# Splitting q and k into parts in the routed block instead of the first block, a gathered flag for the tail rows, and another order of heads

## The chip, the cores and the metric

The kernel runs on one core of a Trainium2 chip. The metric is the device time of one execution in microseconds (us). TensorE multiplies matrices, VectorE, ScalarE and GpSimd work on tiles in SBUF (the first two also on PSUM, into which TensorE writes), and SyncE issues the DMAs. The profile calls them PE, DVE, ACT, POOL and SP; PEld is TensorE's loading of weights.

## The reference

In short, with the code cut: the input is one sequence of 2048 tokens of 128 numbers. The changed part is layer 0's attention and its routed branch, which both start from it:

```python
qkv = (x @ w_qkv).reshape(Bx, Sx, H, 3 * HD)           # 16 heads of 8
attn = relu(q @ k.T / sqrt(HD)); attn /= sum + 1e-6    # layer 0's attention
...
weights = (x @ router_w)[..., 0] + router_b[0]         # x: normalized tokens
topv, topi = jax.lax.top_k(weights, k)                 # k = 256
sel_idx = jnp.sort(topi[:, :k - 1], axis=1)            # 255 tokens
m_sel = m[sel_idx][:, sel_idx]                         # mask of 512 x 512, indices clamped
q = rope(heads(hn @ wq), pos_sel); kk = rope(heads(hn @ wk), pos_sel)
o = softmax(q @ kk.T / sqrt(hd) + m_sel) @ v @ wo
proc = (x1 + gelu(rmsnorm(x1, ln2) @ w1) @ w2) * w_sel # x1 = x_sel + o
out = zeros.at[sel_idx].set(proc) + x * (1 - sel_mask) # scattered back
```

The mask and the positions have 512 rows; a selected token beyond row 511 (a tail row) uses the last one. After layer 0 come a gated MLP with integer weights and a second attention of 16 heads of 64.

## The kernel before

The program is written by hand: each stage is a block in which every engine has its own list of instructions, and semaphores order them across engines. All engines meet at the end of a block. The blocks run in this order: `prepare` (L79), `routed0` (L708), `attention0` (L432), `between` and `attention1`.

`prepare` normalizes the tokens, makes the router's weight of each as a row and as a column, and counts for each token how many weights are larger. VectorE compares in 16 tiles (L258 for the first `ON_ACT` of them, whose count ScalarE forms at L295; L261 with the count in the same instruction for the others). GpSimd finds equal weights, 16 comparisons at L198 and one `affine_select` at L202, and TensorE sums both up in 136 pairs of small matmuls (L353, L355) once `equal_found` is 2. The block also projects q, k and v. q and k are kept as two parts, a high one of reduced precision (ScalarE, L287) and the rest (VectorE's `low`, L252), four chunks of 512 columns each; SyncE stores the four pieces of 1 MB to DRAM (L166) and waits for them.

`routed0` ranks the tokens, makes a one-hot matrix (L877) and gathers the selected tokens with it on TensorE (L1062) into `xs` (L884). Then come RMS norm (L889 to L901), transposes of `hn` (L1094), projections, rotation (L927, L931), and the selected mask: `mask_columns` (L1073) and `mask_slots` (L1135), whose last row of the mask takes the sum of all tail rows, added by GpSimd (L865 to L868) and over partitions by TensorE (L1080). The 16 heads go in four groups: TensorE's `score` of a group (L1129), VectorE's masking with a minimum (L950) for each of two halves of the rows, ScalarE's exponentials (L1035), TensorE's transposes (L1160), copies out of PSUM (`take_probs`, L946 on VectorE and L1028 on ScalarE), and `weigh` (L1169). The sums are inverted (L974) and spread to the columns (`share`, L1043), `oT` is scaled (L979), and the MLP and the scatter follow. `place` (L1087) transposes the one-hot matrix for the scatter at free moments.

SyncE also loads the rows of layer 0's attention in `routed0`: a group of four heads needs four DMAs for q and one for k (`load_rows`, L359), each row copied to several partitions. Groups 0 and 1 are loaded there, groups 2 and 3 at the start of `attention0`. `attention0` runs 16 turns, the first four of which wait for one group of rows each.

## Time and profile before

| | us |
|---|---|
| median of three runs | 1404.8 (1402.68 to 1405.77) |
| profiled execution | 1403.8, with a span of 1401.9 |
| `prepare` | 0 to 44 |
| `routed0` | 44 to 116.6 |
| `attention0` | 116.6 to 446 |
| TensorE busy over the span | 1309.4 (93%) |
| VectorE, ScalarE, GpSimd busy | 1012.3, 750.4, 692.1 |

The span runs from the first to the last instruction of one profiled execution. Busy time of an engine leaves out its waits. A row in order of time gives the start, the length, the engine, the line, the operation with output and input, the count, and in brackets how long the engine was idle before and what ended it. "Issue" as what ended it means that nothing the profile shows was waited for.

### The profile page before, as it was taken

The numbers are of one execution on the slowest core, as the hardware profiler recorded it, in microseconds if no ns is written. First come the engines' busy times: TensorE is split into PE (matmuls) and PEld (weight loads), VectorE is DVE, ScalarE is ACT, GpSimd is POOL, SyncE is SP. The second block draws the span as 40 slices with busy tenths as digits, with TensorE's granted clock in tenths as the row PEclk, the third lists the DMA queues.
The fourth block names the chain that finished last, engine by engine and source line by source line (L and its number), as shares of the span: only waits on it lengthen the run. The fifth ranks groups of instructions, "written<-read, shape, count | busy, mean of one in ns | idle before, by whom it ended". The sixth has DMA issues, their size and how long they took to land.

```text
span 1401.9 us, 25496 instructions
## 1 busy us (share of the span) xinstructions
PE 1309.4 (93%) x9902; PEld 672.0 (48%) x9902; DVE 1012.3 (72%) x1497; ACT 750.4 (54%) x1204; POOL 692.1 (49%) x527
## 2 busy tenths in 40 slices
PE   5778999999999987999999999999999999999897
PEld 3653222222222245555555555555555555555554
DVE  7666888888888865766766666766666666766768
ACT  5375777877777774434444344444344344444343
POOL 4401150100101010568777677777677677777671
PEclk9899999999999999999999999999999999999999
DMA  3411410000000000000000000000000000000000
GB/s 107 154 73 57 130 24 1 2 1 2 1 1 1 2 1 1 1 1 1 1 1 1 1 1 1 1 1 1 1 0 1 1 1 1 1 1 1 1 16 16
DMA packets 18165, 21.50 MB, mean 15 GB/s; under 512 B 7784, under 2 KB 15872, under 8 KB 16512
## 3 DMA queue, kind: packets, MB, share of 16 engines
q1 hardware_dynamic: 18048, 19.88, 4.5%
q8 instruction: 81, 1.33, 0.4%
q14 instruction: 36, 0.29, 0.1%
HBM read 14.63 MB, written 5.24 MB: 14 GB/s over the span
## 4 chain that ended last, share of the span: by engine, by line
PE 43%; DVE 11%; ACT 3%; issue 1%; POOL 1%; DVEq 0%; POOLq 0%; ACTq 0%
PE psum L1822 13%; PE psum L1800 12%; DVE part_max L1964 4%; PE psum L1743 4%; DVE inv L1985 4%; PE psum L1803 3%; ACT prob L1907 2%; PE psum L1781 2%; PE psum L1730 2%; PE psum L1769 2%; PE psum L1721 1%; DVE z L1988 1%; PE psum L1723 1%; PE psum L1722 1%; PE psum L1748 1%
## 5 line engine op out<-in xcount | busy, mean ns | idle before, releaser
L1710 POOL TENSOR_TENSOR acc<-acc,prob 128x1024 f32<-128x1024 f32 (+3 forms) x250 | 492.8, 1971 | 87.4 <-ACT prob L1907 57.6
L1907 ACT ACTIVATE prob<-psum 128x1024 f32<-128x1024 f32 (+1 forms) x320 | 283.6, 898 | 352.9 <-PE psum L1803 345.7
L1964 DVE TENSOR_REDUCE part_max<-psum 128x2 f32<-128x1024 f32 (+2 forms) x320 | 336.8, 1064 | 168.8 <-PE psum L1743 84.3
L696 DVE TENSOR_SCALAR w<-psum 128x512 f32<-128x512 f32 x472 | 305.2, 686 | 57.2 <-PE psum L553 43.2
L647 ACT ACTIVATE w<-psum 128x512 f32<-128x512 f32 x552 | 293.7, 600 | 84.5 <-PE psum L553 84.2
L573 PE MATMUL psum<-w,v_cols 128*32 128x512 f32 x2048 | 273.6, 607 | 0.0
L1822 PE MATMUL psum<-prob,v_pair 128*64 128x512 f32 (+3 forms) x1280 | 250.2, 532 | 0.7 <-POOL prob L1678 0.7
L1800 PE MATMUL psum<-q_hi,k_hi 64*128 64x512 f32 (+3 forms) x640 | 138.5, 429 | 31.0 <-DVE part_max L1964 21.2
L1822 PEld LDWEIGHTS psum<-prob,v_pair 128*64 128x64 f32 x1280 | 87.4, 137 | 145.2 <-issue 134.2
L1743 PE MATMUL psum<-k_hi,q_hi 64*128 64x512 f32 (+3 forms) x640 | 131.9, 409 | 6.1 <-DVE part_max L1964 4.5
L1800 PE MATMUL psum<-q_lo,k_hi 64*128 64x512 f32 (+3 forms) x640 | 118.8, 367 | 0.0
L1800 PE MATMUL psum<-q_hi,k_lo 64*128 64x512 f32 (+3 forms) x640 | 118.7, 367 | 0.0
L1803 PE MATMUL psum<-max_rows,ones_r 64*128 64x512 f32 (+3 forms) x640 | 118.6, 366 | 0.0
L1985 DVE RECIPROCAL inv<-psum 128x512 f32<-128x512 f32 x31 | 103.9, 3353 | 16.6 <-PE psum L1769 16.6
L553 PEld LDWEIGHTS psum<-q_rows,k_rows 32*128 32x128 f32 x768 | 40.0, 181 | 153.8 <-ACT w L647 146.3
L397 POOL TENSOR_SCALAR xa<-xa,rstd_j,shift_j 128x128 f32<-128x128 f32 x16 | 7.0, 453 | 208.1 <-DVE shift_j L389 208.1
L1678 POOL TENSOR_SCALAR_AFFINE_SELECT prob<-prob 128x256 f32<-128x256 f32 x128 | 53.5, 425 | 110.9 <-ACT prob L1907 109.9
L553 PE MATMUL psum<-q_rows,k_rows 32*128 32x512 f32 x768 | 101.2, 493 | 0.1
L1800 PEld LDWEIGHTS psum<-q_hi,k_hi 64*128 64x128 f32 x640 | 61.0, 187 | 78.9 <-DVE part_max L1964 48.3
L1743 PEld LDWEIGHTS psum<-k_hi,q_hi 64*128 64x128 f32 x640 | 60.9, 186 | 77.1 <-issue 40.8
L1706 POOL TENSOR_TENSOR acc<-prob 128x1024 f32<-128x1024 f32 x23 | 54.8, 2384 | 42.3 <-ACT prob L1907 40.5
L573 PEld LDWEIGHTS psum<-w,v_cols 128*32 128x32 f32 x2048 | 40.6, 108 | 63.6 <-ACT w L647 53.3
(303 smaller groups left out, 1404.7 us busy)
## 6 DMA issues: line engine op xcount, KB each, us to landing
q_rows<-q_dram SPq DMA_DIRECT2D x12, 256.0 KB
...
```

The costliest lines, as they stand in the source:

```text
L553: last = nc.tensor.matmul(pair_bank[n % RING][i], k_rows[group][rows, kt * P:(kt + 1) * P], q_rows[group][rows, qc * C:(qc + 1) * C], star ...
L573: last = nc.tensor.matmul(out_bank[turn % 2][h * VW:(h + 1) * VW, :], v_cols[group][:, kt, h, :], w[:, s % WR, h, :], start=(kt == 0), sto ...
L647: nc.scalar.activation(w[:, s % WR, 2 * m + i, :], pair_bank[n % RING][i], ACT.Relu)\
L696: nc.vector.tensor_scalar(w[:, s % WR, 2 * m + 1, :], pair_bank[n % RING][1], 0.0, None, ALU.max)\
L1710: nc.gpsimd.tensor_tensor(sums, sums, prob[:, s % PR, :, q0:C], ALU.add).then_inc(summed, 1)
L1743: last = nc.tensor.matmul(to[:, m, 0:n], q_hi[HALF[m], i * P:(i + 1) * P], k_hi[hp % 2][HALF[m], c * C:c * C + n], start=True, stop=not di ...
L1800: nc.tensor.matmul(to[:, m, q0:C], left[HALF[m], keys], right[HALF[m], at], start=n == 0, stop=False)
L1803: last = nc.tensor.matmul(to[:, m, q0:C], ones_r[HALF[m], :], max_rows[HALF[m], at], start=False, stop=True)
L1822: last = nc.tensor.matmul(out_bank[HALF[m], q0:C], v_pair[hp % 2][:, kt, HALF[m]], prob[:, s % PR, m, q0:C], start=kt == 0, stop=kt == (qc ...
L1907: nc.scalar.activation(prob[:, s % PR, :, q0:C], unit_both[n % RING][:, :, q0:C], ACT.Exp, scale=SCALE)\
L1964: nc.vector.tensor_reduce(part_max[:, :, i, c], unit_both[n % RING][:, :, 0:cols], AX_X, ALU.max)\
L1985: nc.vector.reciprocal(inv[:, :], side_bank).then_inc(inv_done, 1)
```

## The change

The parts of q and k are no longer made in `prepare`. There ScalarE only copies the projections, unsplit, into `sh.raw`, which is the room of `onehotT`; five comparisons instead of seven have their count on ScalarE. In `routed0` ScalarE makes the high parts of all eight chunks first of all, VectorE makes five low parts ahead of `xs` and three after `qm`, and SyncE stores them and waits for the stores before it loads the rows of groups 0 and 1.

The gathered rows get one more column, a flag that is 1 for a tail row; the sum of tails is now two matmuls with that column in place of GpSimd's additions. `row_last` comes before the copy of the turned `hn`, and six mask columns stand ahead of the transposes of `hn`.

In the heads, masking counts each half; ScalarE does the first half of the four heads of group 0 before the second; `score(1)` follows the turn of head 0; ScalarE copies head 1 and VectorE head 15. At the end of the branch the weighing comes before the first `place`, the load of ScalarE's table for the square root comes after the copy of `share`, and the square root before the last placing copy.

```diff
@@ -32,7 +32,8 @@
-XC = D + 1 + 2 * HALF0
+XF = D + 1 + 2 * HALF0
+XC = XF + 1
...
@@ -139,11 +137,9 @@
-        ON_ACT = 7
+        ON_ACT = 5
         SPREAD = C // T
         V_BANK = [1, 2, 3, 0]
-        HIGHS_AFTER = {1: range(NC, 2 * NC)}
-        LOWS_AFTER = {1: range(0, 2), 2: range(2, NC), 7: range(NC, 2 * NC)}
@@ -158,13 +154,6 @@
-            for m in range(2):
-                for n in range(PARTS):
-                    sp.wait_ge([high_done, low_done][n], NC * (m + 1))
-                    to = sh.q_dram[:, n, :] if m == 0 else sh.k_dram[:, n, :, :]
-                    sp.dma_start(to, parts[:, m, n, :].bitcast(F32)).then_inc(parts_stored, 16)
-            sp.wait_ge(parts_stored, 16 * 2 * PARTS)
@@ -190,6 +179,8 @@
+            nc.gpsimd.memset(sh.xa[:, 0:MT, XF:XC], 0.0)
+            nc.gpsimd.memset(sh.xa[:, MT:T, XF:XC], 1.0)
@@ -245,13 +236,6 @@
-            def low(n):
-                m, c = n // NC, n % NC
-                at = slice(c * C, (c + 1) * C)
-                dve.wait_ge(high_done, n + 1)
-                nc.vector.tensor_tensor(parts[:, m, 1, at], bank[4 + c], parts[:, m, 0, at].bitcast(F32),
-                                        ALU.subtract).then_inc(low_done, 1)
@@ -262,8 +246,6 @@
-                for n in LOWS_AFTER.get(t, ()):
-                    low(n)
@@ -279,15 +261,15 @@
-            nc.scalar.activation(sh.xa[:, :, D + 1:XC].rearrange("p t (two j) -> p t two j", two=2), trig[:, :, :, :], ACT.Sin)
-            def high(n):
+            nc.scalar.activation(sh.xa[:, :, D + 1:XF].rearrange("p t (two j) -> p t two j", two=2), trig[:, :, :, :], ACT.Sin)
+            def raw(n):
                 m, c = n // NC, n % NC
                 act.wait_ge(projected, n + 1)
-                nc.scalar.copy(parts[:, m, 0, c * C:(c + 1) * C], bank[4 + c]).then_inc(high_done, 1)
+                nc.scalar.copy(sh.raw[m][:, c * C:(c + 1) * C], bank[4 + c]).then_inc(raw_out, 1)
             for n in range(NC):
-                high(n)
+                raw(n)
@@ -298,8 +280,9 @@
-                for n in HIGHS_AFTER.get(t, ()):
-                    high(n)
+                if t == 1:
+                    for n in range(NC, 2 * NC):
+                        raw(n)
@@ -325,7 +308,7 @@
-                        pe.wait_ge(low_done, c + 1)
+                        pe.wait_ge(raw_out, c + 1)
@@ -344,7 +327,7 @@
-            pe.wait_ge(low_done, NC + 1)
+            pe.wait_ge(raw_out, NC + 1)
...
@@ -753,7 +736,6 @@
-        tails = sh.prob_room[:, 0:(T - MT) // 2 * SLOTS].rearrange("p (t s) -> p t s", s=SLOTS)
@@ -773,7 +755,10 @@
-        tails_added = sem("tails_added")
+        xs_taken = sem("xs_taken")
+        high_done = sem("high_done")
+        low_done = sem("low_done")
+        parts_stored = sem("parts_stored")
@@ -818,15 +803,16 @@
+        part = [[sh.x_high, sh.x_low], [sh.q_rows[1], sh.k_rows[1]]]
+        BY_ACT = [n for n in range(H) if n == 1 or (n % GH >= 2 and n < H - 1)]
+        BY_DVE = [n for n in range(H) if n not in BY_ACT]
         def probT(n):
             room = diag if n % RING < MT else mask
             return room[:, n % MT, :].rearrange("p (k q) -> p k q", k=NS)
         def head(n):
             return RES * (n % GH) + n // GH
-        def by_act(n):
-            return n % GH >= 2
@@ -837,9 +823,16 @@
-            load_rows(sp, sh, 0, sh.q_rows[0], sh.k_rows[0], sh.rows_loaded[0])
             sp.dma_start(w1, a["L0_ffn_w1"]).then_inc(mlp_loaded, 16)
             sp.dma_start(w2, a["L0_ffn_w2"].rearrange("(t p) d -> p t d", p=P)).then_inc(mlp_loaded, 16)
+            for m in range(2):
+                for n in range(PARTS):
+                    sp.wait_ge([high_done, low_done][n], NC * (m + 1))
+                    to = sh.q_dram[:, n, :] if m == 0 else sh.k_dram[:, n, :, :]
+                    sp.dma_start(to, part[m][n][:, :].bitcast(F32)).then_inc(parts_stored, 16)
+            sp.wait_ge(parts_stored, 16 * 2 * PARTS)
+            load_rows(sp, sh, 0, sh.q_rows[0], sh.k_rows[0], sh.rows_loaded[0])
@@ -861,11 +854,6 @@
-            pool.wait_ge(ranked, T)
-            link(nc.gpsimd.tensor_tensor(tails[:, :, :], onehot[:, MT:MT + 6, :], onehot[:, MT + 6:T, :], ALU.add))
-            link(nc.gpsimd.tensor_tensor(tails[:, 0:3, :], tails[:, 0:3, :], tails[:, 3:6, :], ALU.add))
-            link(nc.gpsimd.tensor_tensor(tails[:, 0, :], tails[:, 0, :], tails[:, 1, :], ALU.add))
-            nc.gpsimd.tensor_tensor(tails[:, 0, :], tails[:, 0, :], tails[:, 2, :], ALU.add).then_inc(tails_added, 1)
@@ -880,8 +868,18 @@
+            def low(n):
+                m, at = n // NC, slice(n % NC * C, (n % NC + 1) * C)
+                dve.wait_ge(high_done, n + 1)
+                nc.vector.tensor_tensor(part[m][1][:, at], sh.raw[m][:, at], part[m][0][:, at].bitcast(F32),
+                                        ALU.subtract).then_inc(low_done, 1)
+            for n in range(NC + 1):
+                low(n)
             dve.wait_ge(gathered, 1)
-            link(nc.vector.tensor_copy(xs[:, :, :], sh.psum[:, 4:4 + NS, 0:XC]))
+            nc.vector.tensor_copy(xs[:, :, :], sh.psum[:, 4:4 + NS, 0:XC]).then_inc(xs_taken, 1)
+            dve.wait_ge(xs_taken, 1)
@@ -909,19 +907,18 @@
-            take_turned(0, bank[6])
             dve.wait_ge(tail_summed, 1)
             dve.wait_ge(thr_spread, 1)
-            link(nc.vector.tensor_scalar(keep[:, :], weight, bank[7][:, 0:1], None, ALU.is_le))
             nc.vector.scalar_tensor_tensor(out=row_last[:, :], in0=bank[7][:, SLOTS:2 * SLOTS],
                                            scalar=sh.ident[:, P - 1:P], in1=onehot[:, MT - 1, :],
                                            op0=ALU.mult, op1=ALU.add).then_inc(clamped, 1)
+            take_turned(0, bank[6])
+            link(nc.vector.tensor_scalar(keep[:, :], weight, bank[7][:, 0:1], None, ALU.is_le))
             both = sh.psum[:, 4:4 + NS, 0:2 * D].rearrange("p s (n j) -> p s n j", j=HALF0)
             turned = sh.psum[:, 4:4 + NS, 0:2 * D].rearrange("p s (h two j) -> p s h two j", two=2, j=HALF0)
             sine = xs[:, :, D + 1:D + 1 + HALF0].unsqueeze(2).to_broadcast([P, NS, 4 * H, HALF0])
-            cosine = xs[:, :, D + 1 + HALF0:XC].unsqueeze(2).to_broadcast([P, NS, 4 * H, HALF0])
+            cosine = xs[:, :, D + 1 + HALF0:XF].unsqueeze(2).to_broadcast([P, NS, 4 * H, HALF0])
@@ -937,6 +934,8 @@
+            for n in range(NC + 1, 2 * NC):
+                low(n)
@@ -958,17 +957,16 @@
-                    if s == NS - 1:
-                        last.then_inc(masked, 1)
+                    last.then_inc(masked, 1)
             for n in range(H):
                 if n >= GH:
                     if n % GH == 0:
                         dve.wait_ge(scored, n // GH + 1)
-                    mask_scores(n, 0)
-                    mask_scores(n, 1).then_inc(masked, 1)
+                    for s in range(NS):
+                        mask_scores(n, s).then_inc(masked, 1)
                 if n % GH == GH - 1:
                     for m in range(n - GH + 1, n + 1):
-                        if not by_act(m):
+                        if m in BY_DVE:
@@ -1005,6 +1003,9 @@
+            for n in range(2 * NC):
+                m, at = n // NC, slice(n % NC * C, (n % NC + 1) * C)
+                nc.scalar.copy(part[m][0][:, at], sh.raw[m][:, at]).then_inc(high_done, 1)
@@ -1028,24 +1029,39 @@
-            for n in range(H + 2):
+            def exponential(n, s):
+                return nc.scalar.activation(prob[:, head(n), s, :], prob[:, head(n), s, :], ACT.Exp,
+                                            bias=top[:, head(n), s:s + 1], scale=-1.0,
+                                            accum_out=total[:, s, head(n):head(n) + 1])
+            for s in range(NS):
+                for n in range(GH):
+                    act.wait_ge(masked, s * GH + n + 1)
+                    last = exponential(n, s)
+                    if s == NS - 1:
+                        last.then_inc(exped, 1)
+            take_probs(1)
+            for n in range(GH, H + 2):
                 if n < H:
-                    act.wait_ge(masked, n + 1)
                     for s in range(NS):
-                        last = nc.scalar.activation(prob[:, head(n), s, :], prob[:, head(n), s, :], ACT.Exp,
-                                                    bias=top[:, head(n), s:s + 1], scale=-1.0,
-                                                    accum_out=total[:, s, head(n):head(n) + 1])
+                        act.wait_ge(masked, 2 * n + s + 1)
+                        last = exponential(n, s)
                     last.then_inc(exped, 1)
-                if n >= 2 and by_act(n - 2):
+                if n - 2 in BY_ACT:
                     take_probs(n - 2)
-            nc.scalar.activation(idle[:, :], sh.ones[:, 0:1], ACT.Sqrt)
             act.wait_ge(share_spread, 1)
             nc.scalar.copy(share[:, :], bank[7][:, 0:SLOTS]).then_inc(share_out, 1)
-            for u in range(NC):
+            nc.scalar.activation(idle[:, :], sh.ones[:, 0:1], ACT.Sqrt)
+            def take_placed(u):
                 act.wait_ge(placed, u + 1)
                 nc.scalar.copy(onehotT[:, 0, u * C:(u + 1) * C], bank[PLACE_BANK[u]]).then_inc(placed_by_act, 1)
+            for u in range(NC - 1):
+                take_placed(u)
             act.wait_ge(square_ready, 2)
             nc.scalar.activation(root[:, 1, :], square[:, 1, :], ACT.Sqrt).then_inc(root_done, 1)
+            take_placed(NC - 1)
@@ -1073,12 +1089,14 @@
-            for c in range(2):
-                for r in range(MT - 1):
-                    mask_columns(c, r)
-            pe.wait_ge(tails_added, 1)
-            nc.tensor.matmul(bank[7][:, SLOTS:2 * SLOTS], sh.ones[:, :], tails[:, 0, :], start=True, stop=True)\
-                .then_inc(tail_summed, 1)
+            mask_columns(0, 0)
+            pe.wait_ge(xs_taken, 1)
+            for s in range(NS):
+                last = nc.tensor.matmul(bank[7][:, SLOTS + s * P:SLOTS + (s + 1) * P],
+                                        xs[:, s, XF:XC].to_broadcast([P, P]), sh.ident[:, :], start=True, stop=True)
+            last.then_inc(tail_summed, 1)
+            for c, r in ((0, 1), (0, 2), (1, 0), (1, 1), (1, 2), (2, 0)):
+                mask_columns(c, r)
@@ -1095,7 +1113,7 @@
-            mask_columns(2, 0)
+            mask_columns(2, 1)
@@ -1105,7 +1123,7 @@
-            for c, r in ((2, 1), (2, 2), (3, 0), (3, 1), (3, 2)):
+            for c, r in ((2, 2), (3, 0), (3, 1), (3, 2)):
@@ -1122,7 +1140,7 @@
-                    pe.wait_ge(masked, GH * g)
+                    pe.wait_ge(masked, NS * GH * g)
@@ -1144,17 +1162,15 @@
-                if by_act(n):
-                    pe.wait_ge(probT_by_act, n // GH * 2 + n % GH - 1)
+                if n in BY_ACT:
+                    pe.wait_ge(probT_by_act, BY_ACT.index(n) + 1)
                 else:
-                    pe.wait_ge(probT_by_dve, n // GH * 2 + n % GH + 1)
+                    pe.wait_ge(probT_by_dve, BY_DVE.index(n) + 1)
             def turn_probs(n):
                 pe.wait_ge(exped, n + 1)
                 if n >= 3:
                     wait_probs(n - 3)
-                if n == 2:
-                    pe.wait_ge(masked, GH)
@@ -1162,8 +1178,8 @@
-                wait_probs(GH * g + 1)
-                wait_probs(GH * g + 3)
+                for r in range(GH):
+                    wait_probs(GH * g + r)
@@ -1173,25 +1189,26 @@
-                if n % GH == 1:
+                if n == 0:
+                    score(1)
+                if n % GH == 1 and n > GH:
                     if n + GH - 1 < H:
                         score(n // GH + 1)
                     if n > GH:
                         weigh(n // GH - 1)
-            for u in range(2):
-                place(u)
             pe.wait_ge(share_ready, 1)
             wait_probs(H - 3)
             for s in range(NS):
                 last = nc.tensor.transpose(bank[7][:, s * P:(s + 1) * P], hn[:, s, :], sh.ident[:, :])
             last.then_inc(share_spread, 1)
             weigh(RES - 1)
+            place(0)
             pe.wait_ge(oT_done, 1)
             for s in range(NS):
                 last = nc.tensor.matmul(bank[6][:, s * D:(s + 1) * D], oT[:, s * P:(s + 1) * P], w_att[:, 3, :],
                                         start=True, stop=True)
             last.then_inc(mixed, 1)
-            for u in range(2, NC + 3):
+            for u in range(1, NC + 3):
...
```

## Rows read from the trace of the kernel before

**Rows 1.** Busy time in a stretch: start:end, length, engines, granted clock, DMA share, GB/s.

```profile
116.60:446.00 329.40, 328.43 (x2687) 88.84 (x2688) 277.88 (x512) 256.98 (x491) 41.60 (x47) 0.99 0.08 23
```

**Rows 2.** Instructions of one line: duration ns min/median/max, first and last start, forms.

```profile
L198 POOL TENSOR_SCALAR equal<-g,xa x16: 593/604/2510, 21.7 to 35.8; 128x128 bf16<-128x128 f32 x16
L258 DVE TENSOR_SCALAR prob<-g,xa x7: 898/1140/1327, 21.5 to 30.4; 128x2048 bf16<-128x2048 f32 x1, 128x1920 bf16<-128x1920 f32 x1, 128x1792 bf16<-128x1792 f32 x1, 128x1664 bf16<-128x1664 f32 x1
L261 DVE TENSOR_SCALAR_CACHE_REDUCE prob<-g,xa x9: 339/872/1394, 31.2 to 40.5; 128x1152 bf16<-128x1152 f32 x1, 128x1024 bf16<-128x1024 f32 x1, 128x896 bf16<-128x896 f32 x1, 128x768 bf16<-128x768 f32 x1
```

**Rows 3.** Order of time, GpSimd in the first block (start, length, engine, line, operation).

```profile
28.68 1.94 POOL L198 TENSOR_SCALAR equal<-g,xa 128x128 bf16<-128x128 f32 x1
...
36.47 2.00 POOL L202 TENSOR_SCALAR_AFFINE_SELECT equal<-equal 128x2048 bf16<-128x2048 bf16 x1
```

**Rows 4.** Order of time, TensorE at the end of the first block.

```profile
38.57 0.16 PE L355 MATMUL psum<-minus_b,equal 128*128 128x1 bf16 x1 [6.70 <-issue]
...
43.62 0.19 PE L353 MATMUL psum<-one_b,prob 128*128 128x1 bf16 x1 [1.34 <-issue]
```

**Rows 5.** Waits of SyncE's queue: total us, times, longest.

```profile
SPq L81 <- DMA k_dram<-parts: 6.4, 1, 6.4
...
SPq L81 <- PEq L81: 1.8, 1, 1.8
```

**Rows 6.** Busy time in one microsecond of TensorE's counting, columns as in rows 1.

```profile
39.00:40.00 1.00, 1.00 (x43) 1.00 (x41) 1.00 (x5) 1.00 (x3) 0.00 (x0) 0.50 0.91 360
```

**Rows 7.** Order of time in the routed block, gather to transposes of qk, and a later squaring.

```profile
54.38 2.84 PE L1073 MATMUL psum<-onehot,mask 128*128 128x256 f32 x12
54.44 0.44 DVE L884 COPY xs<-psum 128x274 f32<-128x274 f32 x1 [3.45 <-PE psum L1062]
54.49 1.81 POOL L866 TENSOR_TENSOR prob<-prob 128x768 f32<-128x768 f32 x1
...
54.92 1.53 DVE L889 CUSTOM_DVE_ANT_0 hn<-xs 128x128 f32<-128x128 f32 x1
...
59.11 0.59 PE L1094 MATMUL psum<-ident,hn 128*128 128x128 f32 x2 [0.31 <-DVE hn L901]
...
63.79 0.60 PE L1115 MATMUL psum<-ident,qk 128*128 128x128 f32 x4
...
98.48 0.29 DVE L889 CUSTOM_DVE_ANT_0 hn<-x_sel 128x128 f32<-128x128 f32 x1
```

**Rows 8.** A subtraction from SBUF by its line, and VectorE's wait for the mask.

```profile
L1429 DVE TENSOR_TENSOR x_low<-xnT,x_high x4: 682/684/693, 507.1 to 532.3; 128x512 fp32r<-128x512 f32 x4
...
68.67 0.42 DVE L957 COPY mask_sel<-psum 128x255 f32<-128x255 f32 x1 [2.52 <-PE psum L1135]
```

**Rows 9.** The heads: two lines, three rows in order of time, busy time in a stretch.

```profile
L950 DVE CUSTOM_DVE_ANT_0 prob<-psum,mask_sel x32: 419/421/425, 69.9 to 90.3; 128x256 f32<-128x256 f32 x32
...
L1035 ACT ACTIVATE prob<-prob,top x32: 492/498/511, 72.6 to 93.1; 128x256 f32<-128x256 f32 x32
...
75.32 2.03 PE L1129 MATMUL psum<-kT,wo 32*128 32x256 f32 x16
...
78.20 0.51 ACT L1035 ACTIVATE prob<-prob,top 128x256 f32<-128x256 f32 x1 [1.56 <-DVE top L950]
...
81.40 1.15 PE L1129 MATMUL psum<-kT,wo 32*128 32x256 f32 x16
...
78.20:93.60 15.40, 12.64 (x129) 7.98 (x127) 11.61 (x50) 14.96 (x55) 0.00 (x0) 0.98 0.26 104
```

**Rows 10.** Order of time: a copy of probabilities, and the scaling after the heads.

```profile
74.44 0.69 DVE L946 COPY diag<-psum 128x512 f32<-128x512 f32 x1 [0.84 <-PE psum L1160]
...
96.80 0.42 DVE L979 TENSOR_TENSOR oT<-psum,share 128x256 f32<-128x256 f32 x1 [2.42 <-ACT share L1043]
```

**Rows 11.** Two bursts of row loads in attention 0, columns as in rows 1.

```profile
142.00:143.00 1.00, 1.00 (x12) 0.35 (x12) 0.85 (x3) 0.65 (x3) 0.00 (x0) 1.00 0.84 213
...
163.00:164.00 1.00, 1.00 (x16) 0.35 (x12) 0.84 (x2) 0.64 (x2) 0.00 (x0) 1.00 0.86 276
```

12 lines of the change are left out of this document (5 added, 7 removed).

## The prediction

> **What bounds the kernel now.** I read the page first: the chain of waits can be followed back only into the last part of the span, so for the early stages I went to stretches, then to waits and instructions in order of time. Attention 0 and what follows is TensorE's: from 116.6 to 446 us TensorE is busy 328.43 of 329.40 us [rows 1]. So nothing later absorbs a change: a microsecond by which the end of the routed block moves, moves the end of the kernel. The diff touches only what lies ahead of 116.6 us, so the sum is made there.
>
> The first block ends on GpSimd and then TensorE. GpSimd's 16 comparisons for `equal` take 0.60 us by the median but up to 2.51 [rows 2]; the `affine_select` behind them runs 36.47 to 38.47 [rows 3]. TensorE has then waited 6.7 us, starts counting at 38.57 and ends at 43.8, with a hole of 1.34 us just before its last matmuls [rows 4]. VectorE's last comparison ends before 40.9 [rows 2], and SyncE, after 6.4 us on the last store of parts, still waits 1.8 us for TensorE [rows 5]: neither is last.
>
> In the routed block the path changes hands: the gather (TensorE) until VectorE copies `xs` at 54.44; the norm on VectorE; TensorE's transposes of `hn` at 59.11; rotation; masks; then the heads, where ScalarE's exponentials set the pace (14.96 us busy of 15.40 between 78.2 and 93.6) [rows 7, 9].
>
> **The change part by part.** The profiled execution took 1403.8 us with a span of 1401.9 (1.9 outside it); the median of the runs is 1404.8. I put the sum on the median.
>
> *First block, eight subtractions out, five instead of seven comparisons on ScalarE.* VectorE loses eight `low` instructions and gets two comparisons in the accumulating form. The longest of that form now, 1152 columns, takes 1.39 us [rows 2]; 1408 and 1280 columns come to about 1.7 and 1.5 in proportion, in place of two of about 0.9 to 1.0. VectorE then ends near 37.3, before TensorE needs it. What counts is GpSimd. While VectorE runs the plain comparisons (7 of 0.90 to 1.33 us [rows 2]) a GpSimd instruction takes as long as two of them: the one at 28.68 takes 1.94 [rows 3]. With the accumulating form running it takes 0.60. 16 undisturbed would be 9.6; they span 21.7 to 36.4, 14.7: 5.1 us lost over about 7.7 us of plain comparisons. Five remain, in one unbroken stretch from 21.50 to about 27.1. At one GpSimd instruction for two comparisons, three are done by 27.6 and thirteen follow at a pitch of 0.58: end 35.1 instead of 36.4. Gain 1.3. Bounds: 0, if none gets through in the stretch (first one done at 27.6, fifteen more at 0.58, 36.3), and 1.9, if four do.
>
> The Trainium skill ("SBUF — State Buffer", Who interferes with whom) says that the port pair that the two engines share is held for a whole instruction and that the other engine blocks fully; read strictly that is the bound of 0. The row at 28.68 fits with a blocked engine, but GpSimd did get through between VectorE's instructions.
>
> *The hole of 1.34 us.* TensorE waits there for nothing that the profile shows [rows 4]. What is special is that three microseconds earlier the DMA engines are 0.91 busy with the stores of the parts [rows 6]; I read it as a late refill of instructions behind the stores. The change moves the stores out of this block. Bounds 0 and 1.34; I take 1.3, as no other hole of its kind stands in this stretch.
>
> The Trainium skill ("Runtime: NRT & Kernel Launch", Instruction fetch mechanics) says that refills come in 256-instruction blocks and are hidden by the pace of issue. By that rule the hole would not be the stores' and would stay.
>
> Sum for the first block: 2.6 us earlier (bounds 0 and 3.2).
>
> *Routed block, up to the norm.* ScalarE's eight copies are off the path: ScalarE does nothing else before the square root. VectorE's five `low` stand between the rank work (done at 54.44 − 3.45 = 50.99 [rows 7]) and `xs` at 54.44. The same instruction elsewhere (128x512, both inputs in SBUF) takes 0.684, a pitch of about 0.6 [rows 8]: five make 3.1 of 3.45, so they are hidden; at 0.684 each it is 3.42, still nothing; without the cover 3.1 us. One more column in 137 in the gather costs at most 0.1. The DMA queue: the stores wait behind the mask and weights, and nothing that is needed soon is behind them (row loads: below).
>
> *Tails by GpSimd out.* Its additions run beside the norm, and VectorE's first squaring takes 1.53 at 54.92, as long as GpSimd's addition at 54.49 (to 56.30) lasts; the same instruction later takes 0.29 [rows 7]. So VectorE gets at least 1.2 us, some 1.6 with a second, smaller delay. But TensorE now has its queue in another order: after `xs` (54.9) the tail sum, 0.6, and six mask columns. Twelve such matmuls took 2.84 [rows 7], so the `hn` transposes start at 58.0 (with overlap) to 58.4 instead of 59.11: TensorE, not VectorE, is late next. Gain 0.9 (0 to 1.1). One mask column fewer then stands after the projections: the `qk` transposes, which began at 63.79 [rows 7], stood behind five of them. One is two matmuls, 0.48; their other input is the rotation, which can't be far behind, so I take 0.3 (0 to 0.48). `row_last` moves ahead of `take_turned` and fits into the transposes. Sum 1.2.
>
> *Three more `low` after `qm`.* VectorE waits 2.52 there until 68.67 [rows 8]; three at 0.6 make 1.9: hidden, 0.6 to spare. Without the cover 1.9.
>
> *Heads.* The first scores are masked from 69.9, the first exponential starts only at 72.6, when both halves of a head are there [rows 9]. Now the four of the first half run from about 70.35 to 72.4, and the second half from 72.6 to 74.6; before, all eight ran to 76.6. TensorE turns head 0 at 73.2 and does score(1) from 73.9 instead of 75.32; that takes 1.15, or 2.03 as at 75.32 [rows 9]. Then ScalarE, which now takes head 1 itself (about 0.57), starts head 4 at 76.3, or at 77.4 with the long score, instead of 78.20. I take 1.8 (0.8 to 1.9). After that 0.44 us of ScalarE's idle time between 78.2 and 93.6 can go, as an exponential waits for half a head: I take 0.3 (0 to 0.44). Sum 2.1.
>
> *The end of the heads.* VectorE now copies the last head's probabilities (0.69 [rows 10]) before it inverts the sums, and the shares and the last weighing follow that. Before, the share was held by ScalarE's table load until 96.8, and `oT` started at 96.80 [rows 10]. With exponentials ending at 93.6: turn done 94.4, copy 95.1, inverse and spread 95.8, TensorE's shares 96.3, weighing 97.3, `oT` 97.4. A loss of 0.6 (0.3 to 0.9, the upper with a placing copy ahead of the square root). The table load itself now lies beside this.
>
> *Row loads.* The last `low` ends near 63.5 on the new clock; the store takes 6.4 [rows 5], so the loads of group 0 start at about 71 to 73, not 49. From the burst of group 3's loads at 142 to the next at 163 [rows 11] a group takes 21 us: groups land at 94, 115, 136, 157. Attention wants them at 111.4 and then every 20.6 us (329.4/16 [rows 1]): 111, 132, 153, 173. Hidden, 16 us to spare; cost 0.
>
> Sum: −2.6 + 0.1 − 1.2 − 2.1 + 0.6 = −5.2 us: 1399.6 us.
>
> **The rivals.** (1) The first block gives nothing: GpSimd is shut out for the whole stretch and the hole stays. For it: one long stretch replaces three; the hole shows no cause. Against: the instruction at 28.68 came through. Then −2.6: 1402.2. (2) The heads give nothing: score(1) runs at its slow 2.03 and the tail costs 0.9. Then 0.8 gained and 0.9 lost there: −3.6: 1401.2. Against: TensorE's idle stretch before score(1) is shorter now. (3) Slower: the row loads become the bound, TensorE waiting at a turn of attention 0. It decides from 25 us a group on ((173 − 73)/4); at 28 group 3 lands at 185, 12 late: 1411.6. For it: all four now stand in one chain behind a store. Against: 21 us measured.
>
> **How the numbers follow.** Forecast 0.58 (its own range 1398.0 to 1401.0), rival 1 0.17, rival 2 0.13, rival 3 0.06, others 0.06 spread about no change. About 0.2%, 2.8 us, is what a measurement can tell from none. Faster, below 1402.0: the forecast, rival 2, and a third of rival 1 by its scatter: 0.75. Within: most of rival 1 and the rest: 0.18. Slower: 0.07. The range 1396.8 to 1403.6 holds the forecast with its gains at their upper bounds (3.2 + 1.6 + 2.3 less 0.2, 1397.9) and a scatter of 1.1 below it, and rivals 1 and 2 with as much above.
>
> **What would show it.** GpSimd's last comparison at 35.1, TensorE's counting at 37.3 without a hole, the second block at 41.4 instead of 44.1; the squaring at 0.29; head 4's first exponential 1.8 us nearer the first mask; `oT` 0.6 later behind the last exponential; attention's first matmul at 111.4 with no wait on rows. Wrong would be a `low` that ends after the gather, or a wait for rows at a turn.

## The result, and the profile after

The changed kernel takes 1402.0 us (median of 20 runs, 1397.1 to 1404.8); the kernel before, on the same chip, 1404.2 us (20 runs, 1402.3 to 1407.5). By the medians that is 2.2 us faster. The ratio, which goes by the means (1401.6 and 1404.6), is 0.9979, with a 95% interval of 0.9969 to 0.9989. On a second chip, 12 runs against 17, it is 0.9984 (0.9972 to 0.9997). The forecast was 1399.6 us, 5.2 less than the median then known. The time lies within the range (1396.8 to 1403.6). The interval puts it clear of no change, and it stands right at the 1402.0 below which the prediction counted a time as faster.

The profiled execution of the changed kernel took 1399.64 us with a span of 1397.6, and in it nearly all of the 5.2 us is there, up to attention. The same landmarks, first in the trace of the kernel before (those that the rows ahead of the prediction don't hold), then in the changed one, in order of time:

```profile
21.50 1.29 DVE L258 TENSOR_SCALAR prob<-g,xa 128x2048 bf16<-128x2048 f32 x1
...
44.13 0.18 DVE L874 TENSOR_TENSOR rank<-counts,before 128x16 f32<-128x16 f32 x1 [3.24 <-PEq L81]
...
45.28 1.06 PE L1062 MATMUL psum<-xa,onehot 128*128 128x137 f32 x3 [1.45 <-DVE onehot L877]
...
116.63 0.73 PE L553 MATMUL psum<-x_high,x_low 32*128 32x512 f32 x6 [2.12 <-PEq L711]
```

```profile
20.89 1.28 DVE L242 TENSOR_SCALAR prob<-g,xa 128x2048 bf16<-128x2048 f32 x1
...
34.61 2.00 POOL L193 TENSOR_SCALAR_AFFINE_SELECT equal<-equal 128x2048 bf16<-128x2048 bf16 x1
...
36.72 0.16 PE L338 MATMUL psum<-minus_b,equal 128*128 128x1 bf16 x1 [5.45 <-issue]
...
40.78 0.18 DVE L862 TENSOR_TENSOR rank<-counts,before 128x16 f32<-128x16 f32 x1 [3.94 <-PEq L82]
...
41.93 5.29 PE L1078 MATMUL psum<-xa,onehot 128*128 128x138 f32 x22 [1.45 <-DVE onehot L865]
...
52.19 0.45 DVE L881 COPY xs<-psum 128x276 f32<-128x276 f32 x1 [1.53 <-PE psum L1078]
52.67 0.29 DVE L887 CUSTOM_DVE_ANT_0 hn<-xs 128x128 f32<-128x128 f32 x1
...
55.84 0.38 PE L1112 MATMUL psum<-ident,hn 128*128 128x128 f32 x2
...
60.11 0.33 PE L1133 MATMUL psum<-ident,qk 128*128 128x128 f32 x1
...
72.47 0.51 ACT L1033 ACTIVATE prob<-prob,top 128x256 f32<-128x256 f32 x1
...
88.18 0.69 DVE L945 COPY mask<-psum 128x512 f32<-128x512 f32 x1 [1.76 <-PE psum L1176]
...
91.09 0.42 DVE L977 TENSOR_TENSOR oT<-psum,share 128x256 f32<-128x256 f32 x1 [1.63 <-PE psum L1185]
...
110.92 0.50 PE L536 MATMUL psum<-x_high,x_low 32*128 32x512 f32 x4 [2.12 <-PEq L694]
```

Read from the first comparison (it happened to come 0.61 us earlier in this execution; over all traces it lies between 20.1 and 21.7 us, so that is not the change's), each stage stands like this; the times of before are in rows 7, 9 and 10 and in the first fence:

| landmark, us behind the first comparison | before | after | this stage | forecast |
|---|---|---|---|---|
| VectorE's rank (first block done) | 22.63 | 19.89 | −2.74 | −2.6 |
| `xs` copied (gather done) | 32.94 | 31.30 | +1.10 | +0.1 |
| transposes of `hn` | 37.61 | 34.95 | −1.02 | −0.9 |
| transposes of `qk` | 42.29 | 39.22 | −0.41 | −0.3 |
| first exponential of head 4 | 56.70 | 51.58 | −2.05 | −1.8 |
| `oT` | 75.30 | 70.20 | +0.02 | −0.3 + 0.6 |
| first matmul of attention 0 | 95.13 | 90.03 | 0 | 0 |

The last column sums to −5.2, the one beside it to −5.10. With the earlier loads attention starts 5.71 us earlier, and the span ends 4.3 us earlier (1397.6 for 1401.9). (This is one trace of each kernel; further ones, in the section on the prediction, change what two of the rows say.) So 1.4 us were lost behind the first matmul of attention in this execution, and the median says that it is more as a rule. The stretch in which it goes is visible in the busy time by stretch (columns as in [rows 1]; the third number from the end is the granted clock: 0.50 is 1.2 GHz, 1.00 is 2.4). First before, then after:

```profile
118.00:120.00 2.00, 1.80 (x10) 0.77 (x14) 2.00 (x4) 2.00 (x5) 2.00 (x5) 0.95 0.06 25
120.00:123.00 3.00, 3.00 (x20) 0.49 (x12) 1.62 (x4) 1.12 (x3) 2.37 (x4) 0.50 0.92 276
123.00:124.00 1.00, 1.00 (x12) 0.19 (x4) 0.51 (x1) 0.31 (x1) 0.00 (x0) 0.89 0.94 205
```

```profile
110.00:112.00 2.00, 0.72 (x6) 0.32 (x6) 0.55 (x1) 1.17 (x3) 1.12 (x1) 0.95 0.12 49
112.00:118.00 6.00, 5.71 (x26) 1.64 (x26) 4.22 (x8) 3.90 (x8) 4.65 (x9) 0.50 0.23 81
118.00:119.00 1.00, 1.00 (x8) 0.19 (x4) 0.20 (x1) 0.00 (x1) 0.00 (x0) 0.69 1.00 418
```

Both kernels start attention behind a hole of TensorE of 2.12 us, and in both the clock falls to half soon after: for about 3.4 us before, for about 6.8 us after. Yet no wait tells of it. In all of attention 0, from 110 to 440 us, TensorE waits for two things only (total us, times, longest):

```profile
PE psum L536 <- PEq L694: 2.1, 1, 2.1
PE psum L536 <- DVE w L679: 0.6, 1, 0.6
```

and over attention 0 it is as busy as before, 328.62 us of 329.40 against 328.43 in [rows 1]:

```profile
110.90:440.30 329.40, 328.62 (x2672) 89.34 (x2676) 276.29 (x510) 256.08 (x489) 41.56 (x47) 0.99 0.08 25
```

A busy share can't show the loss: a matmul at half clock is busy too, only longer.

### The profile page after: what moved, and what is told of

The parts are those of the page before. It is cut to its first block, busy times and chain, and to the rows that moved or that the text cites. A ratio compares the mean times of both kernels' runs of the same rounds, so it can differ in the third digit from the quotient of the medians.

```text
span 1397.6 us, 25505 instructions
## 1 busy us (share of the span) xinstructions
PE 1311.2 (94%) x9904; PEld 673.7 (48%) x9904; DVE 1010.6 (72%) x1499; ACT 751.9 (54%) x1208; POOL 684.6 (49%) x525
## 4 chain that ended last, share of the span: by engine, by line
PE 43%; DVE 11%; ACT 3%; issue 1%; POOL 1%; DVEq 0%; POOLq 0%; ACTq 0%
PE psum L1839 13%; PE psum L1817 12%; DVE part_max L1981 4%; PE psum L1760 4%; DVE inv L2002 4%; PE psum L1820 3%; ACT prob L1924 3%; PE psum L1798 2%; PE psum L1747 2%; PE psum L1786 2%; PE psum L1738 1%; DVE z L2005 1%; PE psum L1740 1%; PE psum L1739 1%; PE psum L1765 1%
```

## The experiments

Two numbers are used for all of them. **Attention's start** is the first matmul of attention 0 behind the first comparison of VectorE (90.03 above). **Lost clock** is, over stretches of 2 us, length times one less the granted clock: 3.4 us at half clock are 1.7 us lost. From attention's start it is counted up to 1380 us, as each of these traces has one more half-clock stretch behind that, at its end.

**The changed kernel again.** 

> The changed kernel, unchanged, beside the kernel before, to get the granted clock of every run of both. Theory A (the clock takes part of the gain back): up to the first matmul of attention the changed kernel is ahead by 5.7 us in its profile, and what is lost later is lost in stretches in which TensorE's granted clock stands at half. Then time goes with the mean granted clock in both kernels, by about 0.65 us for each thousandth (the changed kernel's 20 runs so far: 1397.1 to 1398.7 at 0.987 to 0.988, 1404.1 to 1404.8 at 0.979 to 0.980), and at one and the same clock the changed kernel is 4.5 to 6 us faster; the kernel before has on average the higher clock, by 0.003 to 0.006. Rival B (something in the attention itself takes 3 us back, the row loads for instance): at the same clock the changed kernel is only about 2 us faster, and the mean clocks of the two are the same to 0.001.

Measured, 12 runs beside 17 of the kernel before: 1402.71 against 1405.07 us in the mean. Time does follow the mean granted clock, by 0.75 us a thousandth here and 0.79 before. A straight line through each kernel's runs gives, at a mean clock of 0.983, 1401.8 and 1405.2: 3.3 us apart, which is neither A's 4.5 to 6 nor B's 2. The mean clocks are 0.9818 and 0.9831, so again neither. A was wrong in its measure: the mean over the span also counts the half-clock stretches ahead of attention, which reach the time only where TensorE is the late engine. In the traces 8.5 to 10.3 us of clock are lost ahead of 100 us in the kernel before (three traces), 5.1 to 6.8 in the changed one and its variants (but for the one with the stores put back, whose first block is 5 us longer). At the same mean the changed kernel has therefore lost more from attention's start on, where TensorE is the late engine. Attention's start was 89.96 in this trace.

**The hole ahead of attention filled.** 

> Behind the last scatter of the routed block TensorE multiplies two more 128x512 f32 tiles whose result nobody reads, while VectorE and ScalarE finish the block (TensorE stands idle there from 108.80 to 110.92 in the profile of the changed kernel, and 1 us after that its granted clock falls to half for 6.4 us). Theory A: with this hole filled the clock stays at full in the first 10 us of attention; half a clock over 6.4 us is up to 3.2 us of TensorE's work, so the first turn's end comes 1 to 3 us earlier after attention's first matmul than in the changed kernel (28.4 us there), and the median of the runs falls by 1 to 2.5 us against the changed kernel on the same chip. Rival C (the clock falls at attention's start whatever TensorE did in these 2 us, because of the thin stretch behind it, busy 0.64 and 0.71 there): the half-clock stretch stays as it is, the time too, within 0.5 us.

```diff
                 if t % TC == TC - 1:
                     last.then_inc(scattered, 1)
+            for n in range(2):
+                nc.tensor.matmul(bank[4], sh.ident[:, :], onehotT[:, 0, 0:C], start=True, stop=True)
```

Measured: mean 1397.28 us over 6 runs, against 1402.71 without; ratio to the kernel before 0.9942 (0.9923 to 0.9962). Attention's start stayed (89.87). TensorE in order of time, then its stretches at attention's start:

```profile
107.87 1.88 PE L1243 MATMUL psum<-onehotT,ident 128*128 128x512 f32 x4
110.15 0.73 PE L536 MATMUL psum<-x_high,x_low 32*128 32x512 f32 x6 [0.40 <-PEq L694]
```

```profile
112.00:114.00 2.00, 1.80 (x13) 0.58 (x12) 2.00 (x4) 1.85 (x4) 2.00 (x5) 1.00 0.14 57
114.00:118.00 4.00, 4.00 (x28) 0.97 (x24) 2.00 (x4) 1.45 (x3) 1.88 (x3) 0.57 0.43 141
```

The hole is 0.40 us instead of 2.12, and the half-clock stretch about 3.4 instead of 6.8 us. Work that nobody reads made the kernel faster, so rival C falls. A isn't borne out as it stands either: its full clock over the first 10 us did not come in this trace, and the gain, 5.4 us, is more than twice what A allowed (1 to 2.5): the mean clock rose to 0.988, by more than this one stretch holds.

**The same in the kernel before.** 

> The kernel before with the same two unread multiplications behind its last scatter. With them the changed kernel went from a mean of 1402.7 us (12 runs) to 1397.3 (6 runs). Theory A1 (the changed kernel gave part of its gain back at this place, where its granted clock stood at half for 6.4 us against 3.2 us in the kernel before): the kernel before gains at most what half a clock over 3.2 us costs, 0.5 to 1.7 us, and stays at a mean of 1403.3 to 1404.6. Rival A2 (the hole costs both kernels alike, and the later half-clock stretches too hang on what the clock did here): it gains 4 to 7 us, to 1398 to 1401, with a mean granted clock of 0.987 or more against 0.983 without; then the two kernels stand 3 to 5 us apart with the hole filled.

Measured: mean 1402.43 over 12 runs, against 1404.74 for 17 without: 2.3 us, between the two expectations, so neither holds. In its trace no half-clock stretch is left at attention's start.

**And once more in the changed kernel.** 

> The changed kernel with the two unread multiplications once more, since six runs are few. So far the means are 1397.3 with them (6 runs) and 1402.7 without (12 runs), and 1402.4 (12 runs) and 1404.7 to 1405.1 (17 runs each) for the kernel before. Theory (a gain ahead of attention is kept where the clock is, and given back where it is not; the hole at attention's start costs the changed kernel more): mean 1396.5 to 1399, so 4 to 6 us below the kernel before with the hole filled, about what the prediction counted (5.2). Rival (the six runs were luck, and the multiplications bring both kernels the same 2.3 us): mean 1399.5 to 1401.

Measured: mean 1396.52 over 6 runs; with the first six 1396.9 ± 0.8 (standard error). That is at the lower edge of what the theory expects, and not its rival. Over all traces, the clock falls to half within 5 us of attention's start in all nine that keep the hole and in one of the five that fill it. All runs together:

| | hole left | hole filled |
|---|---|---|
| kernel before | 1404.7 ± 0.2 (73 runs) | 1402.4 ± 0.5 (12) |
| changed kernel | 1402.0 ± 0.4 (32 runs) | 1396.9 ± 0.8 (12) |
| the change is worth | −2.7 ± 0.5 | −5.5 ± 1.0 |

With the hole filled the change is worth what the sum said, to within 1 us. The lines through the runs say how the filling works: at a mean clock of 0.983 they give 1401.7 and, filled, 1401.4 for the changed kernel, 1404.8 and 1404.9 for the one before. At one clock the filling changes next to nothing: its gain is clock. With the hole left the two kernels' mean clocks are alike (0.9826 changed, 0.9831 before); filled, the changed kernel's is 0.0024 higher (0.9882, 0.9858). Over its span that is 3.4 us of lost clock, about what it loses less ahead of attention.

**A second trace of the kernel before.** 

> The kernel before once more, for a second trace of it. If the half-clock stretch at attention's start is a mark of each kernel, it lasts 3 to 4 us here (3.2 in the first trace), and 6 to 7 in every changed kernel whose hole isn't filled (6.4 to 7 in the traces so far). If it is a throw of the dice in each run, it can be 6 to 7 here too, or none. In either case its span from attention's first matmul lies within 1 us of the line that ten traces of both kernels give: 1279.7 us and 0.61 us for each microsecond of TensorE's full clock that the granted clock takes away from there on.

Here the stretch lasts 6.8 us too.

```profile
118.00:119.00 1.00, 0.36 (x3) 0.21 (x2) 1.00 (x2) 1.00 (x3) 1.00 (x3) 0.96 0.16 25
119.00:125.00 6.00, 5.98 (x26) 1.32 (x24) 3.77 (x7) 3.15 (x6) 4.00 (x7) 0.50 0.69 188
125.00:126.00 1.00, 1.00 (x12) 0.45 (x12) 0.07 (x1) 0.09 (x1) 0.00 (x0) 0.63 0.13 41
```

So the longer stretch is no mark of the changed kernel. Whether it comes as often in the kernel before, its two traces with the hole (3.4 and 6.8 us) can't show; in all seven of the changed kernel and its variants it is about 6.8. The line held: the span from attention's first matmul is 1287.63 us with 11.94 us of lost clock from there on, and 1279.7 + 0.61 × 11.94 = 1287.0. Five of the traces:

| trace | attention's start | span from there | lost clock from there | line |
|---|---|---|---|---|
| before | 95.13 | 1285.3 | 8.5 | 1284.9 |
| before, again | 96.39 | 1287.6 | 11.9 | 1287.0 |
| after | 90.03 | 1286.7 | 11.9 | 1287.0 |
| after, again | 89.96 | 1288.1 | 13.7 | 1288.0 |
| after, hole filled | 89.87 | 1282.9 | 5.1 | 1282.8 |

From attention on both kernels cost the same for the same clock, to within 1 us. Nothing else in it takes more than that of the gain back; in particular no row load does.

**The stores put back into the first block.** 

> The changed kernel with four stores of 1 MB put back into the first block, to a DRAM tensor that nobody reads: two behind the ninth comparison of VectorE, two behind the fifteenth, so that the DMA engines are busy while TensorE counts, as in the kernel before. Theory of the prediction (the hole of 1.34 us in TensorE's counting came from the stores, behind which its instructions were fetched): a hole of 0.8 to 1.8 us comes back between two counting matmuls and the counting takes about 5.1 us from its first to its last matmul, where the changed kernel takes 3.8. Rival (the hole had to do with what the two engines did, or with where the program's instructions lie, and not with the stores): no hole over 0.3 us, counting 3.8 us. The end of the block itself moves later in any case if the stores land behind 40.5.

```diff
+            sp.wait_ge(raw_out, 2 * NC)
+            for m, at in ((0, 9), (1, T - 1)):
+                sp.wait_ge(compared, at)
+                for n in range(2):
+                    sp.dma_start(sh.spare_dram[m, n], sh.raw[m]).then_inc(x_loaded[0], 16)
+            sp.wait_ge(x_loaded[0], 80)
```

TensorE's counting in order of time, and two microseconds of it:

```profile
36.92 0.16 PE L344 MATMUL psum<-minus_b,equal 128*128 128x1 bf16 x1 [5.48 <-issue]
...
41.96 0.19 PE L342 MATMUL psum<-one_b,prob 128*128 128x1 bf16 x1 [1.32 <-issue]
```

```profile
39.00:40.00 1.00, 1.00 (x44) 1.00 (x42) 0.00 (x0) 0.00 (x0) 0.00 (x0) 0.50 1.07 426
...
41.00:42.00 1.00, 0.04 (x1) 0.05 (x2) 0.00 (x0) 0.00 (x0) 0.00 (x0) 0.50 0.94 393
```

The hole is back, 1.32 us for 1.34 in [rows 4], ahead of the same last two matmuls, with VectorE, ScalarE and GpSimd idle; the counting took 5.3 us. It stands in all four traces with stores in the first block (1.10 to 1.38 us) and in none of the ten others. So the stores made it. The DMA engines need not be busy while it lasts: their share is 0.93 or more here, and 0.00 in the kernel before, whose stores are done by then. That a refill of instructions sits behind the stores is a reading that fits a wait with no releaser at one place of the program; no row names the refill itself.

**Seven plain comparisons again.** 

> The changed kernel with seven plain comparisons on VectorE before the accumulating ones, as the kernel before had, in place of five; nothing else. Theory of the prediction (GpSimd finishes one comparison for about two of VectorE's plain ones while these follow one another, and runs at 0.59 us each only behind them): GpSimd's affine select starts 1.2 to 1.9 us later than in the changed kernel (34.61 there, so at 35.8 to 36.5, as far as the loads of x start alike). Rival: the five fewer subtractions of VectorE in the block brought the gain, and the number of plain comparisons none; then it starts at 34.4 to 34.9 as in the changed kernel, by the same clock from the first comparison (13.7 us behind it).

Measured: GpSimd's select starts at 35.68, 14.92 us behind the first comparison, against 13.72 in the changed kernel: 1.20 us later, at the lower edge of the expectation (1.2 to 1.9). The rival falls, and the second block starts 1.36 us later with it. At the copy of `xs` only 0.45 of that is left (31.75 for 31.30): less of the gather lay at half clock, and it took 9.32 us for 10.23. Attention's start moved by 1.8 us (91.80), with a half-clock stretch of TensorE at 90.7 to 94.1 us, at the end of the heads, where the changed kernel's trace has none.

**The heads in their old order.** 

> The changed kernel with the heads in the order of the kernel before: ScalarE takes both exponentials of a head together and not the first halves of four heads first, the second score group comes behind head 1's transposes and not head 0's, and VectorE copies head 1's probabilities. Head 15's copy stays with VectorE. Theory of the prediction (the heads' new order is worth 2.1 us, 1.8 of it at head 4's first exponential): head 4's first exponential starts 1.5 to 2.2 us later behind head 0's first one, and attention's first matmul 1.8 to 2.4 us later behind the first comparison of the block (90.0 us in the changed kernel). Rival (the heads' order is hidden, since ScalarE is busy without a break until the last head): attention's first matmul moves by less than 0.5 us.

```diff
-        BY_ACT = [n for n in range(H) if n == 1 or (n % GH >= 2 and n < H - 1)]
+        BY_ACT = [n for n in range(H) if n % GH >= 2 and n < H - 1]
...
-            for s in range(NS):
-                for n in range(GH):
-                    act.wait_ge(masked, s * GH + n + 1)
-                    last = exponential(n, s)
-                    if s == NS - 1:
-                        last.then_inc(exped, 1)
-            take_probs(1)
-            for n in range(GH, H + 2):
+            for n in range(H + 2):
                 if n < H:
+                    act.wait_ge(masked, GH + n + 1 if n < GH else NS * (n + 1))
                     for s in range(NS):
-                        act.wait_ge(masked, 2 * n + s + 1)
                         last = exponential(n, s)
...
-                if n == 0:
+                if n == 1:
                     score(1)
```

In this run, and the second group of scores in the changed kernel:

```profile
70.92 1.92 PE L1140 MATMUL psum<-kT,wo 32*128 32x256 f32 x16
...
73.73 0.51 ACT L1033 ACTIVATE prob<-prob,top 128x256 f32<-128x256 f32 x1 [1.95 <-DVE top L949]
```

```profile
70.22 1.15 PE L1147 MATMUL psum<-kT,wo 32*128 32x256 f32 x16
```

Head 4's first exponential lies 53.67 us behind the first comparison (20.06 in this trace), against 51.58: 2.09 us later, where the prediction counted 1.8. Part of it is clock: here and in all three traces of the kernel before, TensorE's second group of scores falls into a half-clock stretch of 3.4 us and takes 1.92 to 2.09 us; in all ten traces with the changed order the clock is full there and it takes 1.15. Against head 0's first exponential, which the expectation named, it is only 0.25 later (5.98 for 5.73), since head 0's own start moved by 1.84: that was badly put. Attention's start moved by 2.6 us (92.60), a little more than expected. The rival falls.

**Head 15's copy with ScalarE again.** 

> The changed kernel with head 15's probabilities copied by ScalarE again. The prediction counted +0.6 us for the copy's move to VectorE, where it stands ahead of the reciprocal and the spread that release the shares. Theory: the output product (oT, 91.09 in the changed kernel, behind a last copy of VectorE at 88.18) comes 0.4 to 1.2 us earlier, and attention's first matmul as much. Rival (ScalarE's copy then stands ahead of its share copy, and what VectorE saves ScalarE spends): oT and attention's start move by less than 0.3 us, or later.

`oT` moves from 70.20 to 69.17 us behind the first comparison and attention's start from 90.03 to 89.00: all else being as in the changed kernel, the copy costs 1.0 us more on VectorE than on ScalarE. Without it VectorE makes its reciprocal as soon as the last exponential is done:

```profile
87.23 0.35 DVE L972 RECIPROCAL total<-total 128x32 f32<-128x32 f32 x1 [1.04 <-ACT prob L1033]
```

**A GpSimd addition beside the squaring.** 

> The changed kernel with one addition of 768 columns put back on GpSimd, released with the squaring of xs, as the kernel before had one beside it; its result is read by nobody. The prediction's step: the squaring of 1.53 us becomes 0.29 because no GpSimd addition lies beside it. Theory: the first squaring takes 1.2 to 2.1 us again (GpSimd's addition 1.81), and the transposes of hn start 0.5 to 1.4 us later (55.84 in the changed kernel, where they wait for TensorE's mask columns for about half a microsecond). Rival (the squaring was slow in the kernel before for another reason, its place behind a copy of VectorE for instance): 0.3 us, and nothing moves.

```profile
52.73 0.29 DVE L891 CUSTOM_DVE_ANT_0 hn<-xs 128x128 f32<-128x128 f32 x1
52.77 1.91 POOL L858 TENSOR_TENSOR prob<-prob 128x768 f32<-128x768 f32 x1 [7.43 <-DVE xs L885]
52.94 1.89 DVE L891 CUSTOM_DVE_ANT_0 hn<-xs 128x128 f32<-128x128 f32 x1
...
56.78 0.59 PE L1116 MATMUL psum<-ident,hn 128*128 128x128 f32 x2 [0.73 <-DVE hn L903]
```

The expectation named the first squaring; the one held up was the second. The addition came 0.04 us behind the first squaring, which stayed at 0.29, and ahead of the second, which took 1.89 and ended 0.15 us behind it. Here the engine that started first kept the other out to its end. The transposes moved by 0.83 us (35.78 behind the first comparison for 34.95) and TensorE, not idle there in the changed kernel, waited 0.73. Attention's start moved by 2.4 us in all, as a half-clock stretch of TensorE fell into the end of the heads (91.1 to 94.5 us), where the changed kernel's trace has none.

The Trainium skill ("SBUF — State Buffer", Who interferes with whom) calls the port pair that the two engines share an exclusive lock; of VectorE's two-port modes it says that whoever issues first gets the pair for the whole instruction and the other blocks fully. This trace agrees, 1.89 us for 0.29, though no row shows the mode of the squaring.

**Both repairs together.** 

> The two unread multiplications, and head 15's copy with ScalarE, which in one profile brought attention's first matmul 1.0 us nearer to the first comparison (89.00 for 90.03 and 89.96). Theory: the two add up, the mean is 0.5 to 1.5 us below that of the changed kernel with the multiplications alone, and 7 to 10 us below the kernel before. Rival (the clock decides which of them counts: an attention that starts 1 us earlier meets its half-clock stretches elsewhere): the mean granted clock differs by 0.002 or more between the two, and the 1 us is not to be seen, or of the other sign.

Measured: mean 1394.21 us over 6 runs, median 1393.5; ratio to the kernel before 0.9927 (0.9914 to 0.9939), 10.4 us faster than its mean on that chip. That is 2.3 us below the changed kernel filled alone, with a mean clock of 0.9892 for 0.9885. The theory allowed 0.5 to 1.5; with standard errors of 0.8 and 1.3 us the two means can't tell 2.3 from the copy's 1.0. It is the fastest kernel of this study.

**The long reciprocal of the second attention in halves.** 

> The kernel of the run named best, and in the second attention VectorE's reciprocal of 512 columns (3.36 us, with a product of 0.69 to 1.18 us behind it) is taken in two halves, with the maximum of one tile between them. In the traces so far the half-clock stretches of the second attention (at about 786, 888, 994, 1100 and 1308 us, some of them in each run) come behind a hole of 1.87 us of TensorE, which waits there for a maximum that stands behind this reciprocal and product. Theory (it is these holes behind which the clock falls): with the two halves no hole of TensorE over 1 us is left at these places, no half-clock stretch either, the mean granted clock is 0.990 or more in most runs, and the mean time falls by 3 to 10 us below that of the run named best (1394.2): 1 to 1.5 us for each of some seven holes, and 1.0 us for each half-clock stretch that goes. Rival (the stretches come wherever they come, and the hole moves to the next maximum): half-clock stretches stay at these times, and the mean moves by less than 2 us.

```diff
-                nc.vector.reciprocal(inv[:, :], side_bank).then_inc(inv_done, 1)
+                nc.vector.reciprocal(inv[:, 0:C // 2], side_bank[:, 0:C // 2])
...
+                nc.vector.reciprocal(inv[:, C // 2:C], side_bank[:, C // 2:C]).then_inc(inv_done, 1)
...
```

The lines cut here put the maximum of one tile between the halves.

This failed: mean 1499.2 us, 105 slower than the run named best. The holes did not go but grew, most of them to between 2.4 and 3.6 us. The reading that fits is that the product behind the second half now falls beside GpSimd (up to 2.60 us, 1.38 before) and that the tile between the halves comes late; no run takes the two apart. TensorE at one hole, and its stretches around it (TensorE alone: time busy, instructions, clock, DMA):

```profile
883.91 0.79 PE L1819 MATMUL psum<-q_hi,k_hi 64*128 64x512 f32 x2 [3.54 <-DVE part_max L1983]
```

```profile
872.00:880.00 8.00, 8.00 (x54) 1.00 0.01 2
880.00:884.00 4.00, 0.47 (x8) 0.87 0.00 0
884.00:890.00 6.00, 6.00 (x31) 0.51 0.00 1
890.00:900.00 10.00, 9.68 (x68) 1.00 0.00 1
```

The run didn't test what it was made for, but it showed the same from the other side. Each of the five holes of 2.4 to 3.6 us between 800 and 970 us has a stretch at half clock behind it, and over 560 to 1390 us the clock is 0.92 to 0.95, where the run named best has 0.97 to 1.00. By the line above, its lost clock is worth some 30 of the 105 us; the rest was not taken apart. In the run named best a hole of 1.89 us (883.93) has a half-clock stretch behind it; in the changed kernel's trace holes of 1.88 us (1099.80) and 2.80 us (1328.25) have none. So the length of a hole alone doesn't decide.

## Why the prediction was right or wrong

*The sum up to attention* held: −5.10 against −5.2 by the table above, which is one trace of each kernel, and −5.8 by the means of three traces of the kernel before and four of the changed one (with the hole filled or not, which comes behind all these stages). In the order of the table those means read −2.6, +0.1, −0.5, −0.4, −2.4, 0.0 and 0, for −2.6, +0.1, −0.9, −0.3, −1.8, +0.3 and 0. The first block gave 2.74 for 2.6 in the first pair, and its two halves were shown apart: the fewer plain comparisons (1.20 in the experiment, 1.3 forecast) and the hole behind the stores (1.32, 1.3 forecast). The row that showed GpSimd getting through between VectorE's instructions [rows 3] was the right one to go by: the strict bound of 0 did not come true. GpSimd's first comparisons in the changed kernel took 2.51, 2.20 and 1.29 us beside the plain form and 0.59 to 0.60 beside the accumulating one. (That the two forms differ the Trainium skill has too, on the page and in the section named above: `tensor_scalar` can take the shared pair when its operands meet certain conditions, the form that also writes out its accumulator isn't among those that can.)

*The gather* came out at +1.10 for +0.1 in the first pair, by the clock. Its matmuls take 0.28 us at full clock and up to 0.60 at half. After the first block the clock is at half in both kernels, but in these traces the changed one starts its gather 3.4 us earlier and spends 5.0 us of it at half (41.93 to about 46.9) where the one before spent 2.8 (45.28 to about 48.1); 2.2 us at half are 1.1 lost. The last rows at half clock, first before, then after (columns as in [rows 1]):

```profile
47.00:48.00 1.00, 1.00 (x7) 1.00 (x6) 1.00 (x2) 0.00 (x0) 1.00 (x3) 0.50 1.05 401
48.00:49.00 1.00, 1.00 (x10) 1.00 (x10) 1.00 (x4) 0.00 (x0) 0.38 (x1) 0.94 1.06 372
```

```profile
46.00:47.00 1.00, 1.00 (x6) 1.00 (x6) 1.00 (x5) 0.30 (x1) 0.00 (x0) 0.53 0.35 105
47.00:48.00 1.00, 1.00 (x11) 1.00 (x11) 1.00 (x6) 0.00 (x0) 0.00 (x0) 1.00 0.27 72
```

The other two traces of the kernel before are unlike the first. In one of them (the one with its hole filled) the clock, TensorE alone, and then VectorE:

```profile
50.00:52.00 2.00, 2.00 (x16) 0.82 0.18 45
```

```profile
55.44 0.44 DVE L884 COPY xs<-psum 128x274 f32<-128x274 f32 x1 [4.97 <-PE psum L1062]
55.92 0.79 DVE L889 CUSTOM_DVE_ANT_0 hn<-xs 128x128 f32<-128x128 f32 x1
```

There the clock is back only at about 50.7 us, and the gather takes 10.6 us in both, for 9.13 in the first trace and 10.0 to 10.6 in the four of the changed kernel. So the 1.10 comes from where the clock came back in one execution of the kernel before, and not from the change: by the means the stage is at the +0.1 that was counted for the extra column. The clock, which moves this stage by 1.5 us from run to run, was not priced.

*Tails, masks, heads*: −1.02 and −0.41 for −0.9 and −0.3 in the first pair, and head 4's start −2.05 for −1.8. TensorE was the late one at the transposes of `hn`, as said. But the term of 0.9 rested on a squaring of 1.53 us in one trace: with the later gather of the other two it took 0.81 and 0.79, as more of GpSimd's additions were done by then, and against those two the stage gave 0.2. At head 4 part of the gain is the clock, as the experiment with the old order shows: the 2.03 us of score(1), which rival 2 carried over, is a row at half clock. The `low` parts were hidden: VectorE still waited 1.53 us for the gather and 0.71 for the mask.

*The end of the heads* came out near its size. The last exponential of the changed kernel:

```profile
86.84 0.50 ACT L1033 ACTIVATE prob<-prob,top 128x256 f32<-128x256 f32 x1
```

It starts 14.4 us behind head 4's first one, for 14.9 before (93.1 in [rows 9]): 0.5 gained for the 0.3 counted. From there to `oT` it is 4.2 us for 3.7: 0.5 lost for 0.6. As the copy by itself costs 1.0, the other changes there gave half of it back.

*The row loads* cost nothing, as said: no wait for rows stands in attention 0. Rivals 1, 2 and 3 did not occur; that the time came out near rival 1's 1402.2 has another reason, and only the stages tell the two apart.

*The step that failed* is the first one: "So nothing later absorbs a change: a microsecond by which the end of the routed block moves, moves the end of the kernel." It was read from TensorE's busy share [rows 1]. That shows that TensorE waits for nothing; it doesn't show that its work takes a fixed time. From attention's first matmul to the end the same work took 1282.9 to 1289.1 us in the traces, by how long the clock stood at half, at 0.61 us a microsecond of lost clock. Of the 5.8 us by which attention starts earlier in the mean (95.9 and 90.1), 2.7 ± 0.5 reached the end. Some two thirds of what is missing can be estimated from the same traces: the changed kernel loses some 3.7 us less of the clock ahead of attention (6.0 for 9.7) and, at nearly the same mean clock (0.9826 and 0.9831), as much more behind its start; 3.7 × 0.61 = 2.3 us. That the time lies within the range all the same is luck: the range reached up to 1403.6 for rivals 1 and 2, and the loss that brought the time there was in none of the terms. (Its lower end takes 0.2 off the gains where the terms' own least losses come to 0.3; that changes nothing here.)

Why the mean clock comes out nearly the same in both kernels, and so higher losses behind attention's start, is not settled. The half-clock stretches there are about 3.4 or 6.8 us long, behind some of the holes and in some of the runs. The filled hole shows that the loss can be taken away, not what decided its size.
